# Cross-attention, twice, with routed and adapter feed-forward layers: query parts written once to the DRAM scratch

### What does this kernel compute?

```python
def reference(x, side, ctx, ...):            # x 64x128x128, side 64x128x128, ctx 64x120x128, float32
    x = x + L0_xattn(layernorm(x), side, ctx)   # keys: 128 projected from side, and the 120 rows of ctx
    x = x + L0_ffn(layernorm(x))                # 8 experts, top 2, silu gate
    x = x + L1_xattn(layernorm(x), ctx)         # keys: 120 projected from ctx
    x = x + L1_ffn(layernorm(x))                # 8 small experts, top 2, gelu
    return x

# both attentions, 16 heads of 8 dimensions:
    q = (x @ Wq + bq).reshape(B, N, 16, 8).transpose(0, 2, 1, 3)
    ...
    attn = softmax(einsum('bhqd,bhkd->bhqk', q, k) * 8 ** -0.5)
    out = einsum('bhqk,bhkd->bhqd', attn, v)
    return out.transpose(0, 2, 1, 3).reshape(B, N, 128) @ Wp + bp
```

### What does the change do?

The scratch of the queries loses the axis that held three copies of each part. One write per pair of sequences takes the place of three. Each of the three loads reads the eight rows of its part three times, through a source whose outer dimension has step zero, into the same 24 rows of the stack as before. The waits on the writes count 16 instead of 48.

```diff
-    q_scr = nc.dram_tensor(tag + "q_rows", (2, 2, NPART, NPART, DH, H, 2, S), BF16, kind="Internal").ap()
+    q_scr = nc.dram_tensor(tag + "q_rows", (2, 2, NPART, DH, H, 2, S), BF16, kind="Internal").ap()
...
                 def write_q(pr):
-                    for k in range(NPART):
-                        sp.dma_start(q_scr[p, pr, :, k].rearrange("a d h b s -> (d h) a (b s)"),
-                                     q_parts[:, :, 2 * pr:2 * pr + 2].rearrange("r a b s -> r a (b s)")).then_inc(q_written[pr], 16)
+                    sp.dma_start(q_scr[p, pr].rearrange("a d h b s -> (d h) a (b s)"),
+                                 q_parts[:, :, 2 * pr:2 * pr + 2].rearrange("r a b s -> r a (b s)")).then_inc(q_written[pr], 16)
...
                 def load_q(pr):
-                    wait_apart(sp, q_written[pr], (g2.n + 1) * 16 * NPART, passed)
+                    wait_apart(sp, q_written[pr], (g2.n + 1) * 16, passed)
                     for a in range(NPART):
                         sp.dma_start(q_st[p][a:TERM_TOP:ROW_STEP, pr].rearrange("r h b s -> r (h b s)"),
-                                     q_scr[p, pr, a].rearrange("c d h b s -> (c d) (h b s)")).then_inc(st_loaded[p][pr], 16)
+                                     q_scr[p, pr, a].rearrange("d h b s -> d (h b s)").unsqueeze(0).to_broadcast([NPART, DH, 2 * H * S])).then_inc(st_loaded[p][pr], 16)
...
                     for pr in range(2):
-                        wait(act, q_written[pr], gj.n * 16 * NPART)
+                        wait(act, q_written[pr], gj.n * 16)
```

### What does the profiler show before the change?

One profiled execution on the slowest core, in us unless ns is written; L12 is line 12 of the kernel. 1 busy time (PEld: TensorE's weight loads), 2 busy tenths in 40 slices (PEclk: granted clock), 3 DMA queues, 4 the chain that ended last, 5 costly groups with the idle time before them and its releaser, 6 DMA issues. The chain is left out here.

```text
span 1577.0 us, 46689 instructions
## 1 busy us (share of the span) xinstructions
PE 1354.2 (86%) x16824; PEld 1116.6 (71%) x16824; DVE 1144.5 (73%) x3522; ACT 875.1 (55%) x1636; POOL 857.6 (54%) x1062
## 2 busy tenths in 40 slices
PE   1699999999999993899999953789888899869998
PEld 0377777777777872899999951567667677647677
DVE  5778889899888964465445444888787897457776
ACT  1277777777677771566666621456555565524444
POOL 4356887788877645344444446666566673022221
PEclk9799999999999996899999985899898999869999
DMA  6667777767777504122222225767666676022221
GB/s 179 201 180 221 220 220 224 215 202 235 215 222 215 179 32 178 53 63 65 65 62 65 64 63 166 219 197 228 206 211 203 204 228 197 25 68 74 67 78 50
DMA packets 183656, 238.89 MB, mean 151 GB/s; under 512 B 39312, under 2 KB 148880, under 8 KB 176272
## 3 DMA queue, kind: packets, MB, share of 16 engines
q1 hardware_dynamic: 164752, 209.27, 43.4%
q0 software_dynamic: 12544, 25.72, 5.3%
q10 hardware_dynamic: 6144, 1.06, 0.4%
HBM read 148.13 MB, written 86.77 MB: 149 GB/s over the span
## 5 line engine op out<-in xcount | busy, mean ns | idle before, releaser
L689 DVE TENSOR_REDUCE L_neg_max<-L_ps_mx 128x2 f32<-128x496 f32 (+1 forms) x768 | 493.4, 660 | 120.3 <-PE L_ps_mx L836 114.4
L551 ACT ACTIVATE L_p<-L_ps_sc 120x512 f32<-120x512 f32 (+1 forms) x768 | 421.2, 599 | 249.5 <-PE L_ps_sc L823 246.1
L836 PE MATMUL L_ps_mx<-stack_k,stack_q 118*128 118x248 bf16 (+1 forms) x2048 | 301.8, 252 | 83.8 <-DMA stack_q<-L_q_rows 44.1
L823 PE MATMUL L_ps_sc<-stack_q,stack_k 122*120 122x128 bf16 (+1 forms) x3072 | 303.2, 223 | 12.7 <-DMA stack_q<-L_mT 11.9
L823 PEld LDWEIGHTS L_ps_sc<-stack_q,stack_k 122*120 122x120 bf16 (+1 forms) x3072 | 242.5, 125 | 76.4 <-issue 34.7
L836 PEld LDWEIGHTS L_ps_mx<-stack_k,stack_q 118*128 118x128 bf16 x2048 | 149.4, 101 | 137.3 <-DMA stack_q<-L_q_rows 49.9
L856 PE MATMUL L_ps_o<-L_p,L_v 120*9 120x128 f32 (+1 forms) x6144 | 222.0, 278 | 2.2 <-ACT L_o_sb L578 1.6
L1419 DVE TENSOR_TENSOR M_hT<-M_act_a,M_ps_g 128x384 f32<-128x384 f32 x136 | 75.4, 554 | 135.3 <-ACT M_act_a L1379 129.1
L856 PEld LDWEIGHTS L_ps_o<-L_p,L_v 120*9 120x9 f32 (+1 forms) x6144 | 144.3, 91 | 39.4 <-issue 21.3
L1327 POOL COPY M_w<-stack_q 128x384 f32 x136 | 69.6, 512 | 152.0 <-PE M_ps_y L1360 146.7
L1197 POOL DMA_INDIRECT routed_in<-R_xn,R_slot x128 | 127.7, 997 | 42.4 <-issue 35.6
(11 more groups left out here) (194 smaller groups left out, 2411.8 us busy)
## 6 DMA issues: line engine op xcount, KB each, us to landing
L_q_rows<-L_q_parts_sb SPq DMA_DIRECT2D x192, 192.0 KB, 3.7
stack_q<-L_q_rows SPq DMA_DIRECT2D x192, 192.0 KB
stack_k<-L_k_rows SPq DMA_DIRECT2D x96, 372.0 KB
stack_k<-L_k_rows SPq DMA_DIRECT2D x96, 180.0 KB
L_k_rows<-L_k_parts_sb SPq DMA_DIRECT2D x32, 372.0 KB, 4.4
M_x<-routed_in SPq DMA_DIRECT2D x136, 64.0 KB
routed_out<-M_y POOLq DMA_DIRECT2D x136, 64.0 KB
x<-L_out SPq DMA_DIRECT2D x32, 256.0 KB, 5.0
```

Source lines behind the costliest of these rows:

```text
L551: nc.scalar.activation(p_t[t][u % 2][:, quarter * 4 * S:(quarter + 1) * 4 * S], ps_sc[n % NSC][0:KEYS[t], :], ACT.Exp).then_inc(sc_read, 1)
L689: nc.vector.tensor_reduce(neg_max[:, b, kk * HPB:(kk + 1) * HPB], v, AX.X, ALU.max, negate=True).then_inc(max_read, 1)
L823: last = mm(ps_sc[n % NSC][0:KEYS[t], j * S:(j + 1) * S], k_st[p][:, b // 2, h, b % 2, k0:k0 + KEYS[t]], q_st[p][:, b // 2, h, b % 2], sta ...
L836: last = mm(ps_mx[i % NMX][:, j * NK:(j + 1) * NK], q_st[p][0:TERM_TOP, b // 2, h, b % 2], k_st[p][0:TERM_TOP, b // 2, h, b % 2], start=Tr ...
```

### How fast was the old version?

| | |
|---|---|
| median of three runs | 1579.42 us (1574.1 to 1580.3) |
| profiled execution, its own time | 1578.68 us |
| its span in the trace | 1577.0 us |
| mean granted TensorE clock | 0.933 |
| busy: TensorE matmul, VectorE, ScalarE, GpSimd | 86%, 73%, 55%, 54% of the span |
| DMA, in all | 183656 packets, 238.89 MB |
| packets under 512 B, under 2 KB, under 8 KB | 39312, 148880, 176272 |
| writes L_q_rows<-L_q_parts_sb | 192, of 192.0 KB each, 3.7 us from issue to landing |
| loads stack_q<-L_q_rows | 192, of 192.0 KB each |
| writes of key parts | 32 of 372.0 KB (layer 0), 32 of 180.0 KB (layer 1) |

### What was expected?

TensorE was taken to set the pace in both attention layers, with query loads arriving late. Gains of 5 (start), 3 (layer 1 start), 10 (query waits) and 4 (shift rows), less 3, gave 19 us: 1579 to 1560 us, range 1547 to 1577.

### Did it help?

The kernel now needs 10.5% more time.

The changed kernel takes 1741.82 us (median of 10 runs, 1734.67 to 1749.43) beside 1575.59 us for the kernel before. The ratio is 1.1053, with a 95% interval of 1.1022 to 1.1084. It is a tenth slower.

What follows compares the result with a forecast made beforehand.

Steps and rivals of the forecast that it cites:

- The loads still move 24 rows of 8 KB each, so they should cost what they cost.: Query loads from the scratch L_q_rows to the stack: rows and size unchanged, so no added cost was counted.
- The other side: Query loads: threefold read cut or spread worse, 64 groups each 0.5 us later, about 1611 us; slower by over 0.5%: 0.10.
- The wait for the two shift rows: TensorE's wait for shift rows sharing the DMA queues: 11.9 us in 19 stalls, 4 us expected back.
- What the saved writes are worth: Query scratch: 128 of 192 writes go, 25 of 239 MB, and four of six SyncE issues before every load.
- The sum: Both attention layers: gains of 5, 3, 10 and 4 us, less 3 us for row maxima, leave 19 us.
- The first fill: Start, first matmul on a stack after 18.20 us wait: fewer issues 2.1, fewer bytes up to 4.3, counted 5 us.
- waits for the row maxima: TensorE: these waits already end 37.4 us of idle time; some gain turns into them, 3 us taken off.
- TensorE set the pace: Long stretches of the attention layers: TensorE busy 484.12 of 510 us in layer 0, 297.90 of 340 in layer 1.
- The DMA share: Long stretches of both attention layers: sixteen DMA engines busy 69%, not full, but delivering the query stack late.

### Why was the prediction wrong?

The prediction was 1560 us, in a range of 1547 to 1577 us, with a chance of 0.10 for slower. The change took 1741.82 us beside 1575.59.

The main cause of the outcome is the spread of the query loads. The threefold read gives each load's source an outer dimension of 3, and the load then runs on 3 DMA engines where the contiguous block of 24 rows ran on 12. With only this done to the kernel before, nothing read twice and nothing saved, it took 1829.20 us beside 1574.56 us. With the same repeated reads issued as loads of eight rows, the changed kernel took 1579.37 us, and with one row read 24 times in each load, so that the outer dimension is 24 and its step is still zero, 1559.81 us.

- "The loads still move 24 rows of 8 KB each, so they should cost what they cost." This is the step that failed. The bytes and the number of 8 KB packets are indeed the same, but each of three engines now moves 8 rows of a load where each of twelve moved 2. Over the kernel, with the packets shared out evenly, that is 192 x 8 x 351 ns = 539 us on each of the three engines, against 192 x 2 x 407 ns = 156 us before. The number of 8 KB packets under way at once shows it: up to twelve before (13 for 4 us), three after. The Trainium skill ("DMA: Bandwidth & Descriptors", section "Rules for kernel authors") states it for this very shape: a leading zero-stride broadcast of c copies confines a DMA to at most c engines. The trace agrees, with three under way for 453 us and more for only 11 us.

- The other side was named, that the threefold read might be spread over the engines worse, but it was priced by a guess, 0.5 us later for each of the 64 groups of loads. Once the number of engines is known it can be priced: the three loads of a pair put 24 packets of 8 KB one after another on each of three engines, where twelve engines had 6 each, which is 24 x 351 ns = 8.4 us against 6 x 407 ns = 2.4 us, 6 us later, by this estimate. At the start the first matmul on a stack came 8.1 us later after the issue of its loads than before, of which their earlier issue took back 2.3 us. Not every group pays this in full, as 64 x 6 us would be 384 us: over all steps TensorE's wait for the query stack went from 44.1 to 159.5 us.

- The wait for the two shift rows was to fall by 4 of 11.9 us and rose to 42.7 us. Why it rose so far is open. That they share DMA engines with the query loads would not explain it alone: with loads on three engines and all writes kept, this wait was only 16.3 us, while the wait for the query stack was 272.6 us. With one write and the loads on twelve engines it fell, to 6.6 us, as forecast.

- What the saved writes are worth was read well but counted somewhat high. The sum gave 19 us. With the loads left contiguous, and the copies written once from the third group on, the kernel took 1567.21 us beside 1574.56 us, 7 us less, or 12 us by the ratio 0.9922. With one write from the start and every load on twelve engines it took 1559.81 us, 15 us less, or 17 us by the ratio 0.9893. The first fill gained less than the 5 us counted for it: with loads on twelve engines its wait went from 18.2 to 15.7 us. Some of the rest turned into waits for the row maxima, 37.4 to 42.3 us, as forecast.

- TensorE set the pace before, as was said, with 484 of 510 us busy. That ends with the change: in layer 0 it is busy for 506 of 580 us. The DMA share, read as "not full", was no safeguard: it is a mean over sixteen engines, and it fell from 0.69 to 0.54 in layer 0 while the wait grew.

### What carries over to other kernels?

Before turning a contiguous block into a broadcast or a split pattern, write down the outermost dimension of both patterns: the merged 24 rows and 3 x 8 rows move the same bytes with the same packets, on 12 engines and on 3. The repeated read cost nothing that shows (8 KB packets of 408 ns with one row read 24 times, 407 ns with none repeated), so it can stay with a large outer dimension, or be issued in pieces whose outer dimension is larger. When a load is waited for longer while the mean DMA share falls, as here, ask whether it runs on few engines; the number of packets of its size under way at once, and the count of the smallest packets, showed here how many.

### What did the runs show beside this?

As long as the query loads ran on twelve engines, leaving out 112 to 128 of the writes was worth 7 to 17 us. With loads on three engines leaving out 128 was worth 87 us: that is the difference between 1829.20 us with three writes and 1741.82 us with one (timed on two occasions, on which the kernel before took 1574.56 and 1575.59 us).

One reading is that the three engines set the pace of the attention layers, so that every other packet on them is paid for. It can be estimated from the trace. If all packets but those of the query loads are shared out evenly over the sixteen engines, each of the three is busy for about 511 of 580 us of layer 0 (60 to 640 us) and 377 of 400 us of layer 1 (1080 to 1480 us); the twelve before come to 369 of 510 and 252 of 340 us. The writes fit: 128 x 24 packets of 28 ns on each engine are 86 us. But this is worked out, not shown, as the trace does not name a packet's engine, and there is a rival. The writes also hold SyncE's queue, which issues the loads. With three writes and loads on three engines their issues take 301 us in all, against 41 us with one write and 128 us in the kernel before. The line of the writes, first with three writes, then with one, both with loads on three engines (ns of one issue: shortest, median, longest):

```profile
L331 SPq DMA_DIRECT2D L_q_rows<-L_q_parts_sb x192: 359/674/10379, 23.6 to 1569.4; - x192
```

```profile
L330 SPq DMA_DIRECT2D L_q_rows<-L_q_parts_sb x64: 359/482/2497, 23.6 to 1470.0; - x64
```

How much of the 87 us comes from the engines and how much from later issues was not taken apart. The match of 86 and 87 us may be chance.

Loads of eight rows and loads of one row 24 times, both with one write, are 1.4% of the time apart (ratios 1.0029 and 0.9893). The traces show the difference in layer 1 alone: from its first matmul for the maxima to its last for the output it takes 404 us with loads of eight rows and 386 us with one row 24 times, while layer 0 takes 553 and 558 us. In layer 1 TensorE then also waits longer for the next group's context rows, whose load stands behind the nine query loads on SyncE's queue: 14.4 us against 3.2 us.

```profile
PE L_misc L791 <- DMA L_srcT<-in_ctx_t: 14.4, 11, 2.0
```

```profile
PE L_misc L789 <- DMA L_srcT<-in_ctx_t: 3.2, 6, 1.0
```

That speaks for the twelve additional issues of a step rather than for the spread, 8 engines against 12, but no run separates the two.
